# Attention on one core: three PSUM banks for the scores and three for the maxima, reduced bank by bank

## The chip, the cores and the metric

One core of a Trainium2 chip runs the whole program. The metric is the device time of one execution in microseconds; it is measured as the median of several runs.

## The reference, cut to what matters

```python
x = x + relu(LN(x) @ w_self.T + (adj @ LN(x)[:, 0])[:, None] * w_neigh.sum(1))   # x: 2048 x 256
t = LN(x)                                          # then one transformer block on t
q, k, v = (t @ W + b).reshape(2048, 8, 32)         # 8 heads of 32
scores = einsum('qhd,khd->hqk', q, k) / sqrt(32)
attn = softmax(scores, axis=-1)                    # over 2048 keys
h = layernorm(t + einsum('hqk,khd->qhd', attn, v) @ Wo + bo)
out = x + gw * expert_ffn(h)                       # the best of 8 experts, 256 -> 1024 -> 256
```

The change touches the softmax alone: it needs each query's maximum over 2048 keys, and the exponentials of the scores minus that maximum.

## The kernel before, in words

The program has four phases: projections, attention (`phase_attend`), routing, experts. Attention works in 32 units `u`, one for each head and each group `c` of 512 queries (`GW`). Every score is computed twice. First as maxima pieces: `piece_of_maxima(u, j)` (L624) makes 128 queries x 512 keys in the tile `ps_m`, and VectorE reduces the rows (L748) into `max_part`; 16 pieces `j` make a unit. `join_maxima` (L755) folds them, TensorE turns the result (`turn_maxima`, L633), VectorE writes it as two f16 rows (`make_row`, L765 and L767), and SyncE's DMAs put these under the queries in `q_st`. Then as scores: L685 makes 128 keys x 512 queries in `ps_e`, with the maximum already subtracted by the extra rows, and ScalarE takes the exponential (L731) into `p_ring`, a ring of three groups of four tiles.

TensorE multiplies each group by the values (`values`, L642). GpSimd adds tiles in pairs (`add_pairs`, L601), and TensorE sums those (`sums`, L655). ScalarE copies both results out (`copy_values`, `copy_sums`); TensorE adds them over column tiles (`over_column_tiles`, L664), and VectorE divides (`normalise`, L772 and L776).

All orders are written out by hand, an instruction list for each engine, with semaphores between them. In unit `u` TensorE issues for `j` from 0 to 15: score `j` of `u`, maxima piece `j` of unit `u + 2`, and behind them at `j` = 1 the last `values` of the unit before; at 5, 9 and 13 one `values`; at 5 and 13 one `sums`; at 8 the turn for `u + 1` and the column tiles of `u - 1`. The turn waits for `d_copied`, which ScalarE's `copy_sums` raises after exponential 6. ScalarE's list is 16 exponentials, with the copy of the values after 2, the copy of the sums after 6, and a weight conversion (L722) after 7. VectorE's list is the reduces of unit `u + 2`, with `make_row(u + 1)` after pieces 6 and 7 and `normalise(u - 1)` after pieces 8 and 9. GpSimd's list is two additions, a weight subtraction, two additions, a weight scaling. Units 0 and 1 get their maxima ahead of the loop, where nothing else runs; units 30 and 31 have no maxima to make for later ones.

The eight PSUM banks (2 KB, 512 f32 columns each) are: `ps_m`, two tiles of two banks; `ps_e`, two of one; `ps_o` and `ps_d`.

Of the kernel before, what the change touches and what calls it, by code (L numbers as in the profile page):

```python
# [8 lines left out]
ALU = mybir.AluOpType  # L9
# [458 lines left out]
def phase_attend(nc, T, dr):  # L468
# [1 line left out]
    UNITS = H * NG  # L470
    QW = 3 * HD
    QM = QW + 2
    PAIRS = NT // 2
    GROUPS = NT // KG
    RING = 3

    with ExitStack() as ctx:
        def sb(name, shape, dt=F32):
            return ctx.enter_context(nc.sbuf_tensor(name, shape, dt))

        def ps(name, shape):
            return ctx.enter_context(nc.psum_tensor(name, shape, F32))
# [7 lines left out]
        p_ring = sb("p_ring", [P, RING, KG, GW])  # L490
        pair_sum = sb("pair_sum", [P, 2, 2, GW])
        stage = sb("stage", [P, FF])
        max_part = sb("max_part", [P, PAIRS])
        max_col = sb("max_col", [P, GT])
        max_row = sb("max_row", [GT, 2, P], F16)
        ones = sb("ones_b", [P, HD])
        add_up = sb("add_up", [P, HD])
        od_raw = sb("od_raw", [P, GT, 2, P])
        inv, o_unit = sb("inv", [P, P]), T["o_unit"]
        ps_m = [ps(f"ps_m{n}", [P, 2, 512]) for n in range(2)]  # L500
        ps_e = [ps(f"ps_e{n}", [P, 512]) for n in range(2)]
        ps_o, ps_d = ps("ps_o", [P, 512]), ps("ps_d", [P, 512])
        ps_s, ps_r = ps_d[:, 0:2 * P], ps_d[0:GT, 2 * P:3 * P]

        q_in = [sem(f"q_in{c}") for c in range(NG)]
        row_in = [sem(f"row_in{c}") for c in range(NG)]
        k_in, k_const = sem("k_in"), sem("k_const")
        pair_done, pair_max = sem("pair_done"), sem("pair_max")
        max_ready, max_turned, row_hi, row_ready = sem("max_ready"), sem("max_turned"), sem("row_hi"), sem("row_ready")
        scores_done, probs_ready = sem("scores_done"), sem("probs_ready")  # L510
        values_done, pairs_added, sums_done = sem("values_done"), sem("pairs_added"), sem("sums_done")
# [103 lines left out]
        @block.tensor  # L615
        def _(pe):
            def piece_of_maxima(u, j):
                head, c, n = u // NG, u % NG, PAIRS * u + j // 2
                if j == 0:
                    pe.wait_ge(q_in[c], 48 * (head + 1))  # L620
                    pe.wait_ge(k_in, 48 * (head + 1))
                if j % 2 == 0 and n >= 2:
                    pe.wait_ge(pair_max, n - 1)
                m = nc.tensor.matmul(ps_m[j // 2 % 2][:, j % 2, :], q_st[0:QW, c, (j // NG) * P:(j // NG + 1) * P],  # L624
                                     k_st[0:QW, head % 2, (j % NG) * GW:(j % NG + 1) * GW], start=True, stop=True)
                if j % 2:
                    m.then_inc(pair_done, 1)

            def turn_maxima(u):
                pe.wait_ge(max_ready, u + 1)  # L630
                if u >= 2:
                    pe.wait_ge(d_copied, u - 1)
                nc.tensor.transpose(ps_r, max_col[:, :], ident[:, :]).then_inc(max_turned, 1)  # L633

            def values(u, g):

                n = GROUPS * u + g
                pe.wait_ge(probs_ready, KG * (n + 1))
                if g == 0 and u:
                    pe.wait_ge(o_copied, u)  # L640
                for i in range(KG):
                    m = nc.tensor.matmul(ps_o[i * HD:(i + 1) * HD, :], v_all[:, KG * g + i, u // NG, :],  # L642
                                         p_ring[:, n % RING, i, :],
                                         start=g == 0, stop=g == GROUPS - 1, skip_group_check=True)
                m.then_inc(values_done, 1)

            def sums(u, half):

                if half == 0:
                    if u:  # L650
                        pe.wait_ge(o_normed, u)
                    pe.wait_ge(row_ready, min(u + 2, UNITS))
                pe.wait_ge(pairs_added, GROUPS * u + 2 * half + 2)
                for i in range(KG):
                    m = nc.tensor.matmul(ps_d[i * HD:(i + 1) * HD, :], ones[:, :], pair_sum[:, i // 2, i % 2, :],  # L655
                                         start=half == 0, stop=half == 1, skip_group_check=True)
                m.then_inc(sums_done, 1)

            def over_column_tiles(u):

                pe.wait_ge(o_copied, u + 1)
                pe.wait_ge(d_copied, u + 1)
                for g in range(GT):
                    m = nc.tensor.matmul(ps_s[g * HD:(g + 1) * HD, :], add_up[:, :],  # L664
                                         od_raw[:, g, :, :].rearrange("p a q -> p (a q)"),
                                         start=True, stop=True, skip_group_check=True)
                m.then_inc(added_up, 1)

            for j in range(NT):
                piece_of_maxima(0, j)  # L670
            turn_maxima(0)
            for j in range(NT):
                piece_of_maxima(1, j)
            pe.wait_ge(k_const, 1)
            pe.wait_ge(ones_ready, 1)
            pe.wait_ge(add_ready, 1)
            for u in range(UNITS):
                head, c = u // NG, u % NG
                for j in range(NT):
                    n = NT * u + j  # L680
                    if j == 0:
                        pe.wait_ge(row_in[c], 32 * (head + 1))
                    if n >= 2:
                        pe.wait_ge(probs_ready, n - 1)
                    nc.tensor.matmul(ps_e[j % 2][:, :], k_st[0:QM, head % 2, j * P:(j + 1) * P], q_st[0:QM, c, :],  # L685
                                     start=True, stop=True).then_inc(scores_done, 1)
                    if u + 2 < UNITS:
                        piece_of_maxima(u + 2, j)
                    if j == 1 and u:
                        values(u - 1, GROUPS - 1)  # L690
                    if j in (5, 9, 13):
                        values(u, j // KG - 1)
                    if j == 5 and u:
                        sums(u - 1, 1)
                    if j == 13:
                        sums(u, 0)
                    if j == 8:
                        if u + 1 < UNITS:
                            turn_maxima(u + 1)
                        if u:  # L700
                            over_column_tiles(u - 1)
            values(UNITS - 1, GROUPS - 1)
            sums(UNITS - 1, 1)
            over_column_tiles(UNITS - 1)

        @block.scalar
        def _(act):
# [16 lines left out]
            for u in range(UNITS):  # L724
                for j in range(NT):
                    n = GROUPS * u + j // KG
                    act.wait_ge(scores_done, NT * u + j + 1)
                    if j % KG == 0 and n >= RING:
                        act.wait_ge(values_done, n - RING + 1)
                        act.wait_ge(pairs_added, n - RING + 1)  # L730
                    nc.scalar.activation(p_ring[:, n % RING, j % KG, :], ps_e[j % 2][:, :], ACT.Exp,  # L731
                                         scale=SCALE / MS).then_inc(probs_ready, 1)
                    if j == 2 and u:
                        copy_values(u - 1)
                    if j == 6 and u:
                        copy_sums(u - 1)
                    if j == 7:
                        weights_hi(u)
# [2 lines left out]

        @block.vector
        def _(dve):
            def reduce_pair(u, i):
                if i == 0 and u:
                    dve.wait_ge(max_ready, u)
                dve.wait_ge(pair_done, PAIRS * u + i + 1)
                nc.vector.tensor_reduce(max_part[:, i:i + 1], ps_m[i % 2][:, :, :].rearrange("p a k -> p (a k)"), AX.X,  # L748
                                        ALU.max).then_inc(pair_max, 1)

            def join_maxima(u):
                dve.wait_ge(pair_max, PAIRS * (u + 1))
                if u:
                    dve.wait_ge(max_turned, u)
                nc.vector.tensor_reduce(max_col[:, :], max_part[:, :].rearrange("p (q a) -> p q a", q=GT), AX.X,  # L755
                                        ALU.max).then_inc(max_ready, 1)
# [21 lines left out]
            nc.vector.tensor_reduce(add_up[:, :], ident[:, :].rearrange("p (g d) -> p d g", d=HD), AX.X,  # L778
                                    ALU.add).then_inc(add_ready, 1)
            for u in range(2):  # L780
                for i in range(PAIRS):
                    reduce_pair(u, i)
                join_maxima(u)
                if u == 0:
                    make_row(0)
            for u in range(UNITS):
                for i in range(PAIRS):
                    if u + 2 < UNITS:
                        reduce_pair(u + 2, i)
                    if i == 3 and u + 1 < UNITS:  # L790
                        make_row(u + 1)
                    if i == 4 and u:
                        normalise(u - 1)
                if u + 2 < UNITS:
                    join_maxima(u + 2)
# [606 lines left out]
```

## Time and profile before

| | us |
|---|---|
| median of 3 runs (869.27 to 870.70) | 870.03 |
| the profiled execution | 867.81 |
| its span | 866.1 |
| TensorE busy in the span | 747.4 |
| VectorE busy | 566.3 |
| GpSimd busy | 528.6 |
| ScalarE busy | 463.3 |
| 256 reduces of the maxima (L748), 1219 ns each | 308.8 |
| 512 exponentials (L731), 600 ns each | 285.3 |

The span runs from the first to the last instruction of one profiled execution; the execution's own time is a little longer. An engine's busy time is the union of its instructions. Matmuls overlap in the records, so busy TensorE time isn't TensorE at its peak. The attention loop runs from about 141.6 us to 642.9 us.

### The profile page before, as it was taken

The page shows a single profiled execution, that of the slowest core. Times are in us where ns is not written, and L with a number is a line of the kernel's source. Part 1 is how long each engine was busy: PE and PEld are TensorE (multiplying, and loading weights), DVE is VectorE, ACT ScalarE, POOL GpSimd, SP SyncE. Part 2 cuts the span into 40 slices and gives each one's busy share as a digit, 9 for nine tenths or more (in the row PEclk, how much of TensorE's full clock was granted, in tenths as well). Part 3 has the DMA queues.
Part 4 walks back from the last instruction along what each step waited for, and adds up shares of the span by engine and source line. Part 5 has one row for each costly group of instructions (what it writes and reads, how often), then busy time and mean ns, then how long its engine had stood idle before and what let it go on. Part 6 is the DMA issues. An engine that isn't in the chain of part 4 may idle for free. (4 is left out here: it accounts for less than half of the span.)

```text
span 866.1 us, 14545 instructions
## 1 busy us (share of the span) xinstructions
PE 747.4 (86%) x5083; PEld 336.7 (39%) x5083; DVE 566.3 (65%) x919; ACT 463.3 (53%) x935; POOL 528.6 (61%) x380
## 2 busy tenths in 40 slices
PE   3699848999999999999999999999756836999996
PEld 1477611222222222222222222222115636988885
DVE  5999338767777677776777767777016653656553
ACT  1577503666766667666666667666720104444442
POOL 2278732778878788787887878878845211333332
PEclk9699976999999999999999999999968758999998
DMA  9786432211212112121111211211116226676660
GB/s 332 310 273 218 139 108 37 80 33 36 80 33 66 50 36 80 33 63 53 35 63 51 60 37 53 63 33 51 32 49 207 67 46 242 240 262 240 234 248 17
DMA packets 64695, 95.07 MB, mean 110 GB/s; under 512 B 11884, under 2 KB 51760, under 8 KB 62448
## 3 DMA queue, kind: packets, MB, share of 16 engines
q1 hardware_dynamic: 61680, 86.00, 30.0%
q0 software_dynamic: 2944, 8.14, 3.3%
q8 instruction: 42, 0.69, 0.3%
q14 instruction: 29, 0.24, 0.1%
HBM read 55.24 MB, written 15.61 MB: 82 GB/s over the span
## 5 line engine op out<-in xcount | busy, mean ns | idle before, releaser
L731 ACT ACTIVATE p_ring<-ps_e 128x512 f32<-128x512 f32 x512 | 285.3, 600 | 186.1 <-PE ps_e L685 183.9
L748 DVE TENSOR_REDUCE max_part<-ps_m 128x1 f32<-128x1024 f32 x256 | 308.8, 1219 | 115.5 <-PE ps_m L624 114.3
L601 POOL TENSOR_TENSOR pair_sum<-p_ring 128x1024 f32<-128x1024 f32 x128 | 298.6, 2352 | 112.9 <-PE ps_d L655 94.4
L685 PE MATMUL ps_e<-q_st,k_st 98*128 98x512 f16 x512 | 197.2, 387 | 22.2 <-ACT p_ring L731 15.1
L624 PE MATMUL ps_m<-k_st,q_st 96*128 96x512 f16 x512 | 199.6, 397 | 10.9 <-DMA q_st<-qh_scratch 8.5
L685 PEld LDWEIGHTS ps_e<-q_st,k_st 98*128 98x128 f16 x512 | 48.9, 96 | 251.9 <-ACT p_ring L731 165.6
L642 PE MATMUL ps_o<-p_ring,v_all 128*32 128x512 f32 x1024 | 136.4, 605 | 1.0 <-ACT p_ring L731 1.0
L1276 ACT ACTIVATE hid<-ps_h,b_b 128x128 f32<-128x128 f32 x184 | 52.5, 370 | 71.5 <-DVE b_b L1294 49.9
L1189 POOL DMA_INDIRECT out<-out_b,to_row x23 | 25.4, 1105 | 94.2 <-DVE out_b L1318 92.6
L655 PE MATMUL ps_d<-pair_sum,ones_b 128*32 128x512 f32 x512 | 67.5, 599 | 2.3 <-POOL pair_sum L601 2.3
L624 PEld LDWEIGHTS ps_m<-k_st,q_st 96*128 96x128 f16 x512 | 49.8, 99 | 40.6 <-DVE max_part L748 13.6
L1214 PE MATMUL ps_h<-th,w1h_b 128*128 128x128 f16 x368 | 51.1, 221 | 6.4 <-DVE tl L1288 3.9
L1214 PE MATMUL ps_h<-tl,w1h_b 128*128 128x128 f16 x368 | 51.2, 221 | 0.0
L1214 PE MATMUL ps_h<-th,w1l_b 128*128 128x128 f16 x368 | 51.2, 221 | 0.0
L1220 PE MATMUL ps_y<-w2h,hid_l 128*128 x184 | 50.2, 273 | 0.0
L1220 PE MATMUL ps_y<-w2h,hid_h 128*128 x184 | 50.2, 273 | 0.0
L1220 PE MATMUL ps_y<-w2l,hid_h 128*128 x184 | 50.2, 273 | 0.0
L772 DVE RECIPROCAL inv<-ps_d 128x128 f32<-128x128 f32 x32 | 30.0, 936 | 25.0 <-PE ps_d L664 25.0
L642 PEld LDWEIGHTS ps_o<-p_ring,v_all 128*32 128x32 f32 x1024 | 20.1, 108 | 54.0 <-ACT p_ring L731 27.5
L1303 DVE TENSOR_SCALAR hid_h<-hid 128x512 f16<-128x512 f32 x46 | 19.5, 423 | 31.5 <-ACT hid L1276 30.3
L1183 POOL DMA_INDIRECT tok<-hx_scratch,from_row x23 | 22.6, 982 | 28.0 <-POOLq L818 21.3
L286 DVE CUSTOM_DVE_ANT_0 junk_v<-adj_b,xn 128x2048 f32<-128x2048 int32 x16 | 36.6, 2286 | 4.6 <-issue 4.0
(186 smaller groups left out, 982.8 us busy)
## 6 DMA issues: line engine op xcount, KB each, us to landing
adj_b<-in_adj SPq DMA_DIRECT2D x16, 1024.0 KB, 7.1
stage<-in_W SPq DMA_DIRECT2D x32, 512.0 KB, 4.0
w1h_b<-w1h SPq DMA_DIRECT2D x23, 512.0 KB
w1l_b<-w1l SPq DMA_DIRECT2D x23, 512.0 KB
k_st<-kh_scratch SPq DMA_DIRECT2D x24, 128.0 KB, 2.6
q_st<-qh_scratch SPq DMA_DIRECT2D x96, 32.0 KB, 2.4
x_all<-in_x SPq DMA_DIRECT2D x4, 512.0 KB, 5.7
kh_scratch<-qk SPq DMA_DIRECT2D x32, 64.0 KB, 3.3
```

Of the source, the lines that this page charges most:

```text
L286: nc.vector.tensor_tensor_reduce(out=junk_v[:, :], in0=adj_b[:, t % RING, :], in1=xn0[:, :], scale=1.0, scalar=0.0, op0=ALU.mult, op1=ALU.add,
L601: nc.gpsimd.tensor_tensor(pair_sum[:, g % 2, :, :], tiles[:, 0:2, :], tiles[:, 2:4, :], ALU.add).then_inc(pairs_added, 1)
L624: m = nc.tensor.matmul(ps_m[j // 2 % 2][:, j % 2, :], q_st[0:QW, c, (j // NG) * P:(j // NG + 1) * P], k_st[0:QW, head % 2, (j % NG) * GW:( ...
L642: m = nc.tensor.matmul(ps_o[i * HD:(i + 1) * HD, :], v_all[:, KG * g + i, u // NG, :], p_ring[:, n % RING, i, :], start=g == 0, stop=g == ...
L655: m = nc.tensor.matmul(ps_d[i * HD:(i + 1) * HD, :], ones[:, :], pair_sum[:, i // 2, i % 2, :], start=half == 0, stop=half == 1, skip_grou ...
L685: nc.tensor.matmul(ps_e[j % 2][:, :], k_st[0:QM, head % 2, j * P:(j + 1) * P], q_st[0:QM, c, :], start=True, stop=True).then_inc(scores_do ...
L731: nc.scalar.activation(p_ring[:, n % RING, j % KG, :], ps_e[j % 2][:, :], ACT.Exp, scale=SCALE / MS).then_inc(probs_ready, 1)
L748: nc.vector.tensor_reduce(max_part[:, i:i + 1], ps_m[i % 2][:, :, :].rearrange("p a k -> p (a k)"), AX.X, ALU.max).then_inc(pair_max, 1)
L772: nc.vector.reciprocal(inv[:, :], ps_s[:, P:2 * P]).then_inc(inv_ready, 1)
L1214: return nc.tensor.matmul(ps_h[f // HALF][:, (f % HALF) * P:(f % HALF + 1) * P], w1_b[w][:, s % 2, kc, f * P:(f + 1) * P], x[:, s % 2, kc ...
L1220: return nc.tensor.matmul(ps_y[s % 2][:, 0:D], hid16[x][:, s % KEPT, f * P:(f + 1) * P], T[w][:, bass.ds(e, 1), f, :].rearrange("p a d -> ...
L1276: last = nc.scalar.activation(hid[:, f, :], ps_h[half][:, (f % HALF) * P:(f % HALF + 1) * P], ACT.Gelu_apprx_tanh, bias=b1_b[:, s % 2, f:f ...
```

## The change

`ps_m` becomes three tiles of one bank instead of two tiles of two banks, and `ps_e` three tiles instead of two; the tile is chosen by the running number modulo 3. The reduce takes one piece of 512 columns, so there are 16 in a unit instead of 8, and `max_part` has 16 columns. Each maxima piece waits for the reduce three pieces back and signals its own end; each score waits for the exponential three tiles back. `make_row` and `normalise` stand at the same places of VectorE's list: behind pieces 7 and 9.

```diff
-    PAIRS = NT // 2
+    BANKS = 3
-        max_part = sb("max_part", [P, PAIRS])
+        max_part = sb("max_part", [P, NT])
-        ps_m = [ps(f"ps_m{n}", [P, 2, 512]) for n in range(2)]
-        ps_e = [ps(f"ps_e{n}", [P, 512]) for n in range(2)]
+        ps_m, ps_e = ([ps(f"ps_{w}{n}", [P, 512]) for n in range(BANKS)] for w in "me")
...
-                if j % 2 == 0 and n >= 2:
-                    pe.wait_ge(pair_max, n - 1)
-                m = nc.tensor.matmul(ps_m[j // 2 % 2][:, j % 2, :], q_st[0:QW, c, (j // NG) * P:(j // NG + 1) * P],
-                                     k_st[0:QW, head % 2, (j % NG) * GW:(j % NG + 1) * GW], start=True, stop=True)
-                if j % 2:
-                    m.then_inc(pair_done, 1)
+                if n >= BANKS:
+                    pe.wait_ge(piece_max, n - BANKS + 1)
+                nc.tensor.matmul(ps_m[n % BANKS][:, :], q_st[0:QW, c, (j // NG) * P:(j // NG + 1) * P],
+                                 k_st[0:QW, head % 2, (j % NG) * GW:(j % NG + 1) * GW], start=True,
+                                 stop=True).then_inc(piece_done, 1)
...
-                    if n >= 2:
-                        pe.wait_ge(probs_ready, n - 1)
-                    nc.tensor.matmul(ps_e[j % 2][:, :], k_st[0:QM, head % 2, j * P:(j + 1) * P], q_st[0:QM, c, :],
+                    if n >= BANKS:
+                        pe.wait_ge(probs_ready, n - BANKS + 1)
+                    nc.tensor.matmul(ps_e[n % BANKS][:, :], k_st[0:QM, head % 2, j * P:(j + 1) * P], q_st[0:QM, c, :],
...
-                nc.vector.tensor_reduce(max_part[:, i:i + 1], ps_m[i % 2][:, :, :].rearrange("p a k -> p (a k)"), AX.X,
-                                        ALU.max).then_inc(pair_max, 1)
+                nc.vector.tensor_reduce(max_part[:, j:j + 1], ps_m[n % BANKS][:, :], AX.X, ALU.max).then_inc(piece_max, 1)
...
-                for i in range(PAIRS):
+                for j in range(NT):
                     if u + 2 < UNITS:
-                        reduce_pair(u + 2, i)
-                    if i == 3 and u + 1 < UNITS:
+                        reduce_piece(u + 2, j)
+                    if j == 7 and u + 1 < UNITS:
                         make_row(u + 1)
-                    if i == 4 and u:
+                    if j == 9 and u:
                         normalise(u - 1)
```

## Rows read from the trace of the kernel before

**Rows 1.** The timeline of TensorE in one unit: start us, us, instruction.

```profile
301.28 0.39 PE L685 MATMUL ps_e<-q_st,k_st 98*128 98x512 f16 x1
...
302.36 0.39 PE L685 MATMUL ps_e<-q_st,k_st 98*128 98x512 f16 x1
...
302.94 0.27 PE L633 MATMUL ps_d<-ident,max_col 128*4 128x128 f32 x1
...
303.71 0.39 PE L685 MATMUL ps_e<-q_st,k_st 98*128 98x512 f16 x1
303.94 0.38 PE L624 MATMUL ps_m<-k_st,q_st 96*128 96x512 f16 x1
304.25 1.07 PE L642 MATMUL ps_o<-p_ring,v_all 128*32 128x512 f32 x8
305.25 0.39 PE L685 MATMUL ps_e<-q_st,k_st 98*128 98x512 f16 x1
305.47 0.38 PE L624 MATMUL ps_m<-k_st,q_st 96*128 96x512 f16 x1
305.69 0.38 PE L685 MATMUL ps_e<-q_st,k_st 98*128 98x512 f16 x1
...
309.21 0.39 PE L685 MATMUL ps_e<-q_st,k_st 98*128 98x512 f16 x1
...
310.37 0.38 PE L685 MATMUL ps_e<-q_st,k_st 98*128 98x512 f16 x1
...
314.39 0.39 PE L685 MATMUL ps_e<-q_st,k_st 98*128 98x512 f16 x1 [0.37 <-ACT p_ring L731]
...
314.93 1.06 PE L642 MATMUL ps_o<-p_ring,v_all 128*32 128x512 f32 x8
...
316.78 0.39 PE L685 MATMUL ps_e<-q_st,k_st 98*128 98x512 f16 x1
```

**Rows 2.** Busy time of each engine over 29 units, in us.

```profile
161.76:610.89 449.13, 431.09 (x2580) 105.22 (x2576) 326.59 (x374) 303.94 (x551) 360.66 (x174) 1.00 0.17 50
```

**Rows 3.** The waits between 200 and 500 us: total us, times, longest us.

```profile
PEld ps_e L685 <- ACT p_ring L731: 98.2, 171, 0.9
...
DVE max_part L748 <- PE ps_m L624: 71.0, 78, 1.6
```

**Rows 4.** The timeline of ScalarE in the same unit.

```profile
301.71 0.60 ACT L731 ACTIVATE p_ring<-ps_e 128x512 f32<-128x512 f32 x1 [1.80 <-PE ps_e L685]
302.20 0.59 ACT L717 ACTIVATE od_raw<-ps_d 128x512 f32<-128x512 f32 x1
302.68 0.60 ACT L731 ACTIVATE p_ring<-ps_e 128x512 f32<-128x512 f32 x1
```

**Rows 5.** The timeline of VectorE in the same unit.

```profile
302.36 1.22 DVE L748 TENSOR_REDUCE max_part<-ps_m 128x1 f32<-128x1024 f32 x1 [1.60 <-PE ps_m L624]
303.90 0.28 DVE L765 TENSOR_SCALAR max_row<-ps_d 4x128 f16<-4x128 f32 x1 [0.32 <-PE ps_d L664]
...
304.42 1.20 DVE L748 TENSOR_REDUCE max_part<-ps_m 128x1 f32<-128x1024 f32 x1
305.55 0.94 DVE L772 RECIPROCAL inv<-ps_d 128x128 f32<-128x128 f32 x1
...
306.73 2.35 DVE L748 TENSOR_REDUCE max_part<-ps_m 128x1 f32<-128x1024 f32 x2
```

**Rows 6.** The timeline of VectorE near 16 us: two products of 512 columns.

```profile
15.80 1.29 DVE L274 TENSOR_TENSOR junk_v<-ident,col 128x512 f32<-128x512 f32 x2
```

**Rows 7.** The timeline of GpSimd in the same unit.

```profile
309.45 4.67 POOL L601 TENSOR_TENSOR pair_sum<-p_ring 128x1024 f32<-128x1024 f32 x2 [1.15 <-PE ps_d L655]
```

**Rows 8.** The timeline of VectorE in the first unit of maxima.

```profile
122.68 9.42 DVE L748 TENSOR_REDUCE max_part<-ps_m 128x1 f32<-128x1024 f32 x8 [4.82 <-PE ps_m L624]
```

**Rows 9.** The timeline of TensorE in the last two units.

```profile
610.89 0.60 PE L685 MATMUL ps_e<-q_st,k_st 98*128 98x512 f16 x2
...
625.49 0.60 PE L685 MATMUL ps_e<-q_st,k_st 98*128 98x512 f16 x2
```

More of the change, by code:

```diff
@@ L507, in phase_attend @@
         k_in, k_const = sem("k_in"), sem("k_const")
-        pair_done, pair_max = sem("pair_done"), sem("pair_max")
+        piece_done, piece_max = sem("piece_done"), sem("piece_max")
         max_ready, max_turned, row_hi, row_ready = sem("max_ready"), sem("max_turned"), sem("row_hi"), sem("row_ready")
@@ L617, in piece_of_maxima @@
             def piece_of_maxima(u, j):
-                head, c, n = u // NG, u % NG, PAIRS * u + j // 2
+                head, c, n = u // NG, u % NG, NT * u + j
                 if j == 0:
@@ L730, in _ @@
                         act.wait_ge(pairs_added, n - RING + 1)
-                    nc.scalar.activation(p_ring[:, n % RING, j % KG, :], ps_e[j % 2][:, :], ACT.Exp,
+                    nc.scalar.activation(p_ring[:, n % RING, j % KG, :], ps_e[(NT * u + j) % BANKS][:, :], ACT.Exp,
                                          scale=SCALE / MS).then_inc(probs_ready, 1)
@@ L743, in _, with reduce_piece @@
         def _(dve):
-            def reduce_pair(u, i):
-                if i == 0 and u:
+            def reduce_piece(u, j):
+                if j == 0 and u:
                     dve.wait_ge(max_ready, u)
-                dve.wait_ge(pair_done, PAIRS * u + i + 1)
-                nc.vector.tensor_reduce(max_part[:, i:i + 1], ps_m[i % 2][:, :, :].rearrange("p a k -> p (a k)"), AX.X,
-                                        ALU.max).then_inc(pair_max, 1)
+                n = NT * u + j
+                dve.wait_ge(piece_done, n + 1)
+                nc.vector.tensor_reduce(max_part[:, j:j + 1], ps_m[n % BANKS][:, :], AX.X, ALU.max).then_inc(piece_max, 1)
             def join_maxima(u):
-                dve.wait_ge(pair_max, PAIRS * (u + 1))
+                dve.wait_ge(piece_max, NT * (u + 1))
                 if u:
@@ L780, in _ @@
             for u in range(2):
-                for i in range(PAIRS):
-                    reduce_pair(u, i)
+                for j in range(NT):
+                    reduce_piece(u, j)
                 join_maxima(u)
@@ L786, in _ @@
             for u in range(UNITS):
-                for i in range(PAIRS):
+                for j in range(NT):
                     if u + 2 < UNITS:
-                        reduce_pair(u + 2, i)
-                    if i == 3 and u + 1 < UNITS:
+                        reduce_piece(u + 2, j)
+                    if j == 7 and u + 1 < UNITS:
                         make_row(u + 1)
-                    if i == 4 and u:
+                    if j == 9 and u:
                         normalise(u - 1)
```

## The prediction, made before the changed kernel was run

> **What bounds the kernel now.** I first read the totals of the steady stretch. One (head, query group) unit takes 15.50 us, from the first score matmul behind one `sums` to the same one a unit later [rows 1]; between 161.76 and 610.89 us lie 29 units, 449.13 us, so 15.49 us each. In that stretch [rows 2] TensorE is busy 431.09 of 449.13 us at full granted clock, GpSimd 360.66, VectorE 326.59, ScalarE 303.94. TensorE's figure looks like a wall, but matmul records overlap, so a small stall leaves no idle time in it. Second, therefore, the starts of the matmuls in one unit [rows 1], a clock with its zero at 301.28:
>
> - score to its maxima piece 0.23 and on to the next score 0.22, so 0.445 a piece; maxima piece to `values` 0.31 (0.09 more than to a score); `values` to score 1.00; `values` plus `sums` 1.85; turn of the maxima plus column tiles 0.77 (302.94 to 303.71).
> - Without stalls a unit is 16 x 0.445 + 2 x 1.09 + 2 x (0.09 + 1.85) + 0.77 = 13.95 us, call it 13.93 from the unrounded starts. So about 1.56 us of 15.50 are stalls.
>
> Where they are is seen by setting the starts against 0.445: score 8 is 0.19 late (302.36), the turn 0.13 (302.94), score 12 0.19 (306.32, against 305.69 + 0.445), score 13 0.05, score 0 of the next unit 0.28 (310.37, against 309.21 + 2 x 0.445 = 310.10), scores 4 and 5 together 0.72 (314.39 is score 5; from 310.37 it would be 0.89 + 1.09 + 3 x 0.445 later). The sum is 1.56. Third, the waits [rows 3]: the weight loads of the scores wait for ScalarE's exponentials, VectorE waits for TensorE. The mechanism is in the ScalarE rows [rows 4]: the exponential starts 0.43 after its score (301.28 to 301.71), and the score two tiles later starts 0.65 after the exponential's start (301.71 to 302.36). A ring of two thus costs 1.08 us per two tiles where TensorE needs 0.89. VectorE has slack: it is the TensorE and ScalarE exchange over two `ps_e` banks that sets the unit.
>
> **The change, part by part.** (1) A score waits for the exponential three tiles back. (2) A maxima piece waits for the reduce three pieces back; before, pieces 2i and 2i+1 waited for pair i-2, so up to four pieces were in flight. (3) VectorE does 16 reduces of 512 columns a unit instead of 8 of 1024. (4) 16 waits and 16 increments on TensorE instead of 8 each.
>
> Price of (3). The 1024-wide reduce takes 1.22, and in a row of two it comes every 1.13 (2.35 for two) [rows 5]. The trace has no 512-wide reduce from PSUM; the nearest row is the 512-wide product of SBUF tiles, two in 1.29, so about 0.69 each, one every 0.60 [rows 6]. I take 0.69 and 0.60, since halving 1024 elements at about 1.04 ns an element (1.22 less 0.69 over 512) gives the same. Below, no fixed part at all: half of each, 0.61 and 0.57. Above, no overlap with the next one: 0.69 and 0.69. So two small reduces cost 1.20 where one large cost 1.13, and VectorE's unit grows by 0.5: 16 x 0.60 + join 0.28 + `make_row` 0.52 + `normalise` 1.18 = 11.6 us, under 15.
>
> Of the 1.13 of the wide reduce 1024 x 1.04 ns = 1.06 goes with the columns, so the rows put what each reduce pays again at 0.07. The Trainium skill (VectorE: DVE Perf Modes, the section on the TRN2 errata) has 120 cycles beside one per element from PSUM at 0.96 GHz, so 0.66 for 512 columns, and says that many small tiles pay it each time. By this rule an estimate of the gain in the sum below would fall by 2 x 0.06 us a unit, to about 6.5 us in all. No run so far shows which.
>
> Price of (4): scores already carry a wait each and follow in 0.22 when it is met, so nothing; above, score 0, which has an extra wait for its row, starts 0.09 after its release instead of 0 to 0.01, which bounds it at 0.09 a unit. I take 0.05.
>
> Price of (1) and (2), by walking the unit with the intervals above, zero at score 6:
> - Scores 6, 7, 8 at 0, 0.45, 0.89. Score 8 no longer stalls, but the turn behind it waits for ScalarE's copy of the sums (`d_copied`), which comes after exponential 6: copy at 0.92 to 1.51 [rows 4], turn at 1.66 as before. Score 9 stays at 2.43. This part gains nothing.
> - Scores 10 to 13 at 3.97, 4.41, 4.86, 5.30: exponential 10, at 4.40, frees its bank at 5.05, and no score waits. Maxima piece 13 could go at 5.52.
> - VectorE: `make_row` waits for the column tiles (2.62), takes 0.52, reduces 8 and 9 at 3.14 and 3.74, `normalise` at 4.33 for 1.18 (305.55 to 306.73) [rows 5], reduce 10 at 5.51. It ends at 6.19. Piece 13 needs it: with 0.06 to wake, 6.25. That is a new stall of 0.73 on TensorE, behind which `values` and `sums` queue. Before, pieces 12 and 13 needed only pair (8, 9), done ahead of `normalise`.
> - `values` at 6.56, score 14 at 8.41 (before 309.21, so 7.93), score 0 at 9.30 (the 0.05 of (4) is added at the end), score 1 at 9.75, its piece at 9.97 (its bank is free at 9.80: piece 14 at 8.63, reduce 0.42 later, as 302.36 stands to the piece at 301.95 [rows 5], 0.69, and 0.06), `values` at 10.28, score 2 at 11.28. Exponential 2 at 11.71, the copy of the values at 12.20, exponential 3 at 12.68, ready for TensorE at 13.33; scores 4 and 5 go at 12.17 and 12.61 with no stall, and `values` of group 0 waits for exponential 3 by 0.19. Before it started at 13.65 (314.93). Then 1.85: score 6 at 15.18.
> - GpSimd: its two additions take 4.67 and begin 0.24 behind score 14 (309.21 to 309.45) [rows 7]; they end at 13.3, and the next `sums` is at 14.2. It isn't the bound. The row DMAs follow `make_row`, which doesn't move.
>
> So of 1.56 us of stalls there stay 0.33 at the turn and 0.19 at `values`, and 0.73 come new at piece 13: 15.18, with (4) 15.23, a gain of 0.27 us a unit. Over 29 units that is 7.8 us.
>
> The rest: the first unit has neither copy nor `normalise`, and loses stalls of about 1.2 us until score 6 of the second. The two units of maxima ahead of the loop run at VectorE's pace, 8 reduces in 9.42 [rows 8]; 16 x 0.60 + 0.09 is 9.7, but the first starts one matmul (0.43 here) sooner: plus 0.2 at most. The last two units have no maxima and are ScalarE's exchange alone, 14.60 us long (610.89 to 625.49) [rows 9]; the same walk with three banks gives 13.7, so 0.9 here and about 0.3 up to the last `sums`. The sum is 7.8 + 1.2 + 0.9 + 0.3 - 0.2 = 10.0 us. The profiled execution took 867.81 (its span 866.1), so it would be 857.8; the median of the runs is 2.2 above that execution, and against it I predict 860.0 us.
>
> **The range of this case.** With the low price of (3) reduce 10 ends 2 x 0.03 + 0.08 = 0.14 sooner, the unit is 15.04; with the high one and 0.09 for (4) it is 15.18 + 2 x 0.09 + 0.09 = 15.45, and the maxima ahead of the loop cost 2 x (11.1 - 0.4 - 9.4) = 2.6 instead of 0.2. Over 29 units the gain is 13.3 or 1.2, with the rest 2.2 or -0.2: 854.5 to 869.0.
>
> **Rivals.**
> - TensorE's own order is left: piece 13 doesn't stall, because reduce 10 is done by 5.46. Then the unit is 13.93 + 0.33 + 0.19 = 14.45, 1.05 x 29 + 2.2 = 32.6 us less, 837 us. For it: VectorE idles some 70 us in the waits [rows 3] and could catch up. Against it: the chain `make_row`, two reduces, `normalise`, reduce is in order on one engine and is 0.73 too long, five times what the low price takes off. Chance 0.10. The Trainium skill (Perfetto Trace Analysis, Matmuls) would have matmul groups rotate through different banks so that the evacuation overlaps, and by this rule the third bank brings all of this.
> - Slower: the small reduce costs much more than the rows say. The place is the same chain, with two intervals and one duration in it. Each 0.01 on all of them is 0.03 a unit; the main gain is used up at 0.09 more, all of it at about 0.12, a reduce of 0.81 every 0.72. At 0.84 every 0.75, piece 13 goes at 6.70 and the unit is 15.68, 0.18 over today's: 29 x 0.18 + about 1 for the maxima ahead of the loop, less 2.2, gives 874 us. For it: no such reduce is in the trace. Against it: two shapes agree on 0.69. Chance 0.14.
> - No change: the semaphores of (4) cost some 0.02 each on TensorE, 16 x 0.02 = 0.32 a unit, and eat the gain; 870 us, 868.3 to 871.7. For it: score 0 shows 0.09 for two waits. Against it: the 0.22 interval of all the others. That the third score bank alone does little is already in the walk. Chance 0.13.
>
> Forecast 0.63. This kernel's measurement can tell about 0.2%, 1.7 us, from no change. Faster: 0.63 + 0.10, and 0.01 of the third case: 0.74; same 0.12; slower 0.14. Leaving out the slower case and a good half of the first rival, the range is 850 to 869.
>
> **What would show it.** Right: reduces of about 0.69 us; a wait of `ps_m` for VectorE of about 0.7 us once a unit, at piece 13; the turn still 1.66 us behind score 6; score 0 with at most 0.1 of stall; a unit of about 15.2 us; last units of about 13.7. Wrong: reduces of 0.8 or more, or waits of `ps_m` at other pieces, since pieces 1 and 5 of the next unit clear their banks by only 0.17 us and a slower VectorE would hold those too; or no wait of `ps_m` at all, and a unit under 14.6.

## The result, and the profile after

| kernel | median, us | ratio to before (95% interval) |
|---|---|---|
| before, 4 runs | 870.37 | |
| changed, 4 runs | 855.56 | 0.984 (0.981 to 0.987) |
| changed, measured again, 6 runs | 856.87 | 0.986 (0.983 to 0.988) |

860.0 us was predicted, in a range of 850 to 869. The change makes the kernel faster by 1.4 to 1.6%. The first medians differ by 14.8 us and those of the second measurement by 10.9 (867.79, measured beside it, and 856.87); the two profiled executions differ by 10.4 us (867.81 and 857.44). Single executions of one kernel lie up to 5 us from their median, in one case 5.7, so differences between medians and between single executions aren't the same number. The steady unit is the better place to read: its median is 15.18 us in both traces of the changed kernel, and single units of the steady stretch are at most 0.09 longer.

First four groups of the changed kernel's profile: the two costliest, the maxima pieces and the scores.

```profile
L747 DVE TENSOR_REDUCE max_part<-ps_m 128x1 f32<-128x512 f32 x512 | 322.1, 682 | 82.1 <-PE ps_m L623 80.0
L729 ACT ACTIVATE p_ring<-ps_e 128x512 f32<-128x512 f32 x512 | 275.9, 607 | 184.9 <-PE ps_e L683 184.8
...
L623 PE MATMUL ps_m<-k_st,q_st 96*128 96x512 f16 x512 | 202.8, 398 | 25.5 <-DVE max_part L747 17.1
L683 PE MATMUL ps_e<-q_st,k_st 98*128 98x512 f16 x512 | 194.9, 386 | 1.3 <-ACT p_ring L729 1.3
```

The small reduce takes 682 ns; the prediction took 0.69 us from a product on SBUF. TensorE's idle time has moved from the scores, which waited for ScalarE, to the maxima pieces, which wait for VectorE. The row of the scores before was

```profile
L685 PE MATMUL ps_e<-q_st,k_st 98*128 98x512 f16 x512 | 197.2, 387 | 22.2 <-ACT p_ring L731 15.1
```

Next the timeline of TensorE in one unit of the changed kernel, which answers to [rows 1].

```profile
299.48 0.39 PE L683 MATMUL ps_e<-q_st,k_st 98*128 98x512 f16 x1
...
300.36 0.38 PE L683 MATMUL ps_e<-q_st,k_st 98*128 98x512 f16 x1
...
301.13 0.27 PE L631 MATMUL ps_d<-ident,max_col 128*4 128x128 f32 x1 [0.17 <-ACT od_raw L715]
...
301.91 0.39 PE L683 MATMUL ps_e<-q_st,k_st 98*128 98x512 f16 x1
...
304.76 0.38 PE L683 MATMUL ps_e<-q_st,k_st 98*128 98x512 f16 x1
305.73 0.39 PE L623 MATMUL ps_m<-k_st,q_st 96*128 96x512 f16 x1 [0.59 <-DVE max_part L747]
306.05 1.06 PE L640 MATMUL ps_o<-p_ring,v_all 128*32 128x512 f32 x8
...
307.91 0.39 PE L683 MATMUL ps_e<-q_st,k_st 98*128 98x512 f16 x1
...
308.79 0.38 PE L683 MATMUL ps_e<-q_st,k_st 98*128 98x512 f16 x1
...
309.75 1.07 PE L640 MATMUL ps_o<-p_ring,v_all 128*32 128x512 f32 x8
310.75 0.39 PE L683 MATMUL ps_e<-q_st,k_st 98*128 98x512 f16 x1
...
312.81 1.07 PE L640 MATMUL ps_o<-p_ring,v_all 128*32 128x512 f32 x8
...
314.66 0.39 PE L683 MATMUL ps_e<-q_st,k_st 98*128 98x512 f16 x1
```

Count from 299.48, score 6, and set each start beside the walk:

| event | predicted | measured |
|---|---|---|
| score 8 | 0.89 | 0.88 |
| turn | 1.66 | 1.65 |
| score 9 | 2.43 | 2.43 |
| score 13 | 5.30 | 5.28 |
| maxima piece 13 | 6.25 | 6.25 |
| score 14 | 8.41 | 8.43 |
| score 0 | 9.30, later with (4) | 9.31 |
| `values` after score 1 | 10.28 | 10.27 |
| `values` of group 0 | 13.33 | 13.33 |
| next score 6 | 15.18, with (4) 15.23 | 15.18 |

Piece 13 waits 0.75 us behind its score's interval (305.73 against 304.76 + 0.22); the bracket shows only 0.59, as the record of the matmul ahead runs on. Between 200 and 500 us TensorE's matmuls of the maxima wait for VectorE once a unit:

```profile
PE ps_m L623 <- DVE max_part L747: 11.2, 19, 0.6
```

The weight loads of pieces 1 and 5 wait for VectorE as well, 0.19 us each in this unit, but their matmuls start 0.21 and 0.22 behind their scores (309.23 to 309.44, 312.07 to 312.29), as those without a wait do. VectorE in the same unit shows why, and answers to [rows 5].

```profile
302.10 0.28 DVE L763 TENSOR_SCALAR max_row<-ps_d 4x128 f16<-4x128 f32 x1 [0.68 <-PE ps_d L631]
302.41 0.28 DVE L765 SCALAR_TENSOR_TENSOR max_row<-ps_d,max_row 4x128 f16<-4x128 f32 x1
302.62 1.27 DVE L747 TENSOR_REDUCE max_part<-ps_m 128x1 f32<-128x512 f32 x2
303.81 0.94 DVE L770 RECIPROCAL inv<-ps_d 128x128 f32<-128x128 f32 x1
304.79 0.29 DVE L774 TENSOR_TENSOR o_unit_t<-ps_d,inv 128x128 f32<-128x128 f32 x1
304.99 2.47 DVE L747 TENSOR_REDUCE max_part<-ps_m 128x1 f32<-128x512 f32 x4
```

Reduce 10 is the first of the four at 304.99. It ends at 305.67, and piece 13 starts at 305.73. A row of four takes 2.47, so one comes every 0.60 ((2.47 - 0.68) / 3). The busy times over 29 units answer to [rows 2]:

```profile
162.74:602.93 440.19, 413.23 (x2580) 118.55 (x2576) 338.87 (x603) 295.12 (x551) 360.57 (x174) 1.00 0.17 51
```

449.13 us have become 440.19, and VectorE's busy time has grown by 12.3 us, 0.42 a unit; the prediction's terms give 0.56 (16 x 0.60 less 8 x 1.13), which it wrote as 0.5.

### The profile page after: what moved, and what is told of

Its sections match the earlier page's. It is cut to its first block and busy times, and to the rows that moved or that the text cites. A ratio compares the mean times of both kernels' runs of the same rounds, so it can differ in the third digit from the quotient of the medians.

```text
span 855.7 us, 14801 instructions
## 1 busy us (share of the span) xinstructions
PE 732.0 (86%) x5083; PEld 352.7 (41%) x5083; DVE 579.9 (68%) x1175; ACT 454.0 (53%) x935; POOL 528.5 (62%) x380
## 5 line engine op out<-in xcount | busy, mean ns | idle before, releaser
L747 DVE TENSOR_REDUCE max_part<-ps_m 128x1 f32<-128x512 f32 x512 | 322.1, 682 | 82.1 <-PE ps_m L623 80.0
L729 ACT ACTIVATE p_ring<-ps_e 128x512 f32<-128x512 f32 x512 | 275.9, 607 | 184.9 <-PE ps_e L683 184.8
L623 PE MATMUL ps_m<-k_st,q_st 96*128 96x512 f16 x512 | 202.8, 398 | 25.5 <-DVE max_part L747 17.1
L683 PE MATMUL ps_e<-q_st,k_st 98*128 98x512 f16 x512 | 194.9, 386 | 1.3 <-ACT p_ring L729 1.3
```

The costliest lines, as they stand in the source:

```text
L623: nc.tensor.matmul(ps_m[n % BANKS][:, :], q_st[0:QW, c, (j // NG) * P:(j // NG + 1) * P], k_st[0:QW, head % 2, (j % NG) * GW:(j % NG + 1) ...
L683: nc.tensor.matmul(ps_e[n % BANKS][:, :], k_st[0:QM, head % 2, j * P:(j + 1) * P], q_st[0:QM, c, :], start=True, stop=True).then_inc(score ...
L729: nc.scalar.activation(p_ring[:, n % RING, j % KG, :], ps_e[(NT * u + j) % BANKS][:, :], ACT.Exp, scale=SCALE / MS).then_inc(probs_ready, 1)
L747: nc.vector.tensor_reduce(max_part[:, j:j + 1], ps_m[n % BANKS][:, :], AX.X, ALU.max).then_inc(piece_max, 1)
```

## The experiments

The theory of the prediction is that three stalls of TensorE are left or made in the changed kernel, and that each can be taken away or made longer alone: 0.33 at the turn, 0.73 at piece 13, 0.19 at `values` of group 0. The rival theories are named with each run. "Unit" below is the interval between two turns of the maxima (L631, or the line that it has there) in the steady stretch.

**The changed kernel again.** No edit.

> The changed kernel once more, unaltered, in more rounds beside the kernel before. The two profiled executions differ by 10.4 us (867.81 and 857.44), the two medians by 14.8. Theory A (the walk: 15.49 to 15.18 us a unit, 29 units, and some 2 us at both ends, is the whole effect): the gain is 10 to 12 us, a ratio of 0.987 to 0.989, and the 14.8 was scatter of four executions. Theory B (something that the two traces don't show gains another 4 us): the ratio stays at 0.982 to 0.985.

Measured: 856.87 us, 0.986 (0.983 to 0.988), unit 15.18. Of A and B neither is excluded by the ratio, which puts the gain at about 12.4 us with 2 to either side; the medians differ by 10.9. By the unit, and by the stages below, 11.3 us are accounted for within attention, so nothing asks for the 4 us of B.

**Small reduces alone, two score banks, four single maxima banks.**

```diff
-    BANKS = 3
+    EB, MB = 2, 4
```

with `EB` in place of `BANKS` for `ps_e`, and `MB` for `ps_m`, in the tiles, the waits and the moduli.

> The small reduces alone: two banks for scores as before, four single banks for the maxima pieces, each reduced by itself. Theory A (the two score banks set the unit before, and 16 small reduces hide in VectorE's idle time while piece 13 waits only for reduce 9): a unit of 15.4 to 15.5 us and no wait of a maxima piece for VectorE in the steady units, 869 to 872 us, the same as before. Rival (the small reduces or their added waits cost on the path): over 874 us. Rival (the small reduces, which free banks earlier, are themselves the gain): under 866.

Measured: 867.42 us, 0.999 (0.997 to 1.002), unit 15.50. The waits between 200 and 500 us show no maxima piece waiting for VectorE, and the scores waiting for ScalarE as before:

```profile
PEld ps_e L683 <- ACT p_ring L729: 99.6, 175, 0.9
ACT p_ring L729 <- PE ps_e L683: 96.7, 78, 1.8
```

So (3) and (4) cost the steady unit nothing while the ring of maxima is deep enough; both rivals fall.

**Two score banks, three maxima banks.** The same edit with `EB, MB = 2, 3`; one PSUM bank isn't used.

> Two banks for scores, three single banks for the maxima: the ring of maxima loses depth, the scores gain none. Theory A: score 13 at 5.53 after score 6, piece 13 could go at 5.76 but waits for reduce 10, which ends at 6.19, so 6.25: a stall of 0.49 us a unit at piece 13, the unit 15.9 to 16.0 us, 882 to 886 us. Rival (VectorE's slack of 4 us a unit lets it catch up and depth doesn't matter): 869 to 872 us.

Measured: 880.20 us, 1.015 (1.012 to 1.017), unit 16.01. The unit is 0.02 over what was worked out (15.50 + 0.49); the time is 2 us under the range that was given, which was made from a before of 870 while before ran at 867.79 beside it. The shallower ring alone costs 0.51 us a unit, and piece 13 shows it (the start of an idle interval in brackets is again shorter than the delay):

```profile
310.74 0.39 PE L623 MATMUL ps_m<-k_st,q_st 96*128 96x512 f16 x1 [0.34 <-DVE max_part L747]
```

From 16.01 the third score bank brings 0.83: to 15.18. Taken in this order, the change is a good half and a bad half, 0.83 gained by the scores' bank and 0.51 lost with the fourth maxima bank. The two parts depend on each other, since earlier scores make piece 13 wait longer: 0.49 was worked out for its stall with two score banks, and it is 0.75 with three.

**`normalise` behind reduce 10.**

```diff
-                    if j == 9 and u:
+                    if j == 10 and u:
                         normalise(u - 1)
```

> The changed kernel with one edit: normalise stands behind reduce 10 instead of reduce 9 in VectorE's order. Theory A (piece 13 waits for reduce 10, and that one for normalise): reduce 10 ends at 5.3 after score 6, piece 13 goes at 5.52 without a wait, the sums wait for nothing (normalise ends at 6.4, they are due at 6.7), and the unit falls from 15.18 to about 14.45 us: 21 us less than the changed kernel, about 835 us. Rival (VectorE is too slow as a whole, or another wait takes the place, the sums on o_normed first of all): the unit stays over 14.9 and the time over 848 us.

Measured: 834.54 us, 0.960 (0.958 to 0.963), unit 14.43. VectorE's order in one unit of it:

```profile
307.65 1.27 DVE L747 TENSOR_REDUCE max_part<-ps_m 128x1 f32<-128x512 f32 x2
309.11 0.69 DVE L747 TENSOR_REDUCE max_part<-ps_m 128x1 f32<-128x512 f32 x1 [0.20 <-PE ps_m L623]
309.72 0.95 DVE L770 RECIPROCAL inv<-ps_d 128x128 f32<-128x128 f32 x1
```

and TensorE's pieces 12 and 13 with what follows, which go in their own intervals:

```profile
309.57 0.38 PE L623 MATMUL ps_m<-k_st,q_st 96*128 96x512 f16 x1
309.79 0.38 PE L683 MATMUL ps_e<-q_st,k_st 98*128 98x512 f16 x1
310.01 0.38 PE L623 MATMUL ps_m<-k_st,q_st 96*128 96x512 f16 x1
310.32 1.07 PE L640 MATMUL ps_o<-p_ring,v_all 128*32 128x512 f32 x8
```

The whole 0.75 us is gone, by the place of one step (`normalise`, two instructions) in a list. VectorE does the same work.

**The two copies of ScalarE one exponential earlier.**

```diff
-                    if j == 2 and u:
+                    if j == 1 and u:
                         copy_values(u - 1)
-                    if j == 6 and u:
+                    if j == 5 and u:
                         copy_sums(u - 1)
```

> The changed kernel with ScalarE's two copies one exponential earlier: the values after exponential 1 instead of 2, the sums after 5 instead of 6; normalise stays behind reduce 9. Theory A (the turn waits 0.33 us for the copy of the sums and with it the whole chain of make_row, two reduces, normalise, reduce 10; values of group 0 wait 0.19 for exponential 3, which is behind the copy of the values): both go, the wait at piece 13 stays at 0.73, since its chain moves with the turn, and the unit falls from 15.18 to about 14.66 us, the time by 15 to about 841 us. Rival (the copies come to wait themselves and delay the exponentials behind them): 850 us or more.

Measured: 837.21 us, 0.966 (0.963 to 0.969), unit 14.65. The unit is as expected (14.66); the time is 4 us lower than worked out from it. The profiled executions show where: 19.9 us less than the changed kernel (837.52 against 857.44), of which 15.4 are in 29 units, 1.9 in the rest of the loop (from its first score to the last column tiles it takes 470.5 instead of 487.8), and 2.6 in phases that the edit doesn't touch. Piece 13 still stalls, now behind an earlier turn:

```profile
309.49 0.27 PE L631 MATMUL ps_d<-ident,max_col 128*4 128x128 f32 x1
...
314.09 0.39 PE L623 MATMUL ps_m<-k_st,q_st 96*128 96x512 f16 x1 [0.59 <-DVE max_part L747]
```

The distance from turn to piece 13 is 4.60 us here and 4.60 in the changed kernel (301.13 to 305.73): the chain hangs on the turn.

**The copy of the sums alone.** The second half of that edit.

> The changed kernel with the copy of the sums alone behind exponential 5 instead of 6; the copy of the values stays behind exponential 2. Theory A: the turn's 0.33 goes, the chain of VectorE moves up with it and the wait at piece 13 stays 0.73, the wait of values for exponential 3 stays 0.19: a unit of 14.85 us, 9 to 10 us less than the changed kernel, about 847 us. Rival (the wait at piece 13 isn't tied to the turn, and takes back what the turn gives): 15.18 us and 856 us as before the edit.

Measured: 846.88 us, 0.974 (0.970 to 0.978), unit 14.85. So the turn's stall is worth 0.33. The one at `values` is worth 0.20 by difference (14.85 to 14.65); its copy wasn't moved alone.

**Both: `normalise` behind reduce 10 and both copies earlier.**

> Both edits: normalise behind reduce 10 and the two copies one exponential earlier. Theory A (the three stalls 0.33, 0.73 and 0.19 are independent and are all that is left): TensorE's own order, a unit of about 13.95 us, 820 us. Rival (GpSimd, 12.6 us of work a unit plus its waits for the sums and for the staged weights, or the sums waiting for o_normed, now sets the unit): 14.2 us or more a unit, 828 us or more.

Measured: 814.99 us, 0.940 (0.937 to 0.943), unit 13.89; the unit is theory A's to 0.06, and the rival falls. The three stalls add up: 0.75 + 0.33 + 0.20 = 1.28, and the unit fell by 1.29. The median is 5 us lower than given, the profiled execution (818.91) 1 us. This is the fastest version of the study, 6.0% under the kernel before and 4.7% under the changed one (0.940 by 0.986). Its unit is TensorE's own order, which the prediction put at 13.93: between 200 and 500 us the busy times are

```profile
200.00:500.00 300.00, 300.00 (x1926) 88.75 (x1923) 256.76 (x454) 220.19 (x411) 269.05 (x130) 1.00 0.19 59
```

TensorE has no gap in its records, and GpSimd, at 269 of 300 us, is next.

**One more instruction in VectorE's chain.** This run and the next two add an idle instruction that writes a tile nobody reads.

```diff
                     if j == 7 and u + 1 < UNITS:
                         make_row(u + 1)
+                        nc.vector.tensor_tensor(spare[:, :], ident[:, :], ident[:, :], ALU.mult)
```

> The changed kernel with one idle product of 128 columns (SBUF to SBUF, of no use to the result) behind make_row in VectorE's order; such a one delays the next instruction by about 0.20 us. It doubles no other wait. Theory A (reduce 10 sets piece 13 and nothing on VectorE gives the 0.2 back): the wait at piece 13 grows from 0.73 to about 0.93, the unit from 15.18 to 15.38 us, the time by about 6 us to 862 us; this is also what reduces dearer by 0.07 each would have done. Rival (VectorE's idle time absorbs it): 15.18 us and 856 us.

Measured: 914.43 us, 1.055 (1.050 to 1.059), unit 17.05. Both expectations were far off, because the instruction wasn't 0.2 us long. GpSimd and VectorE in one unit:

```profile
301.46 4.68 POOL L601 TENSOR_TENSOR pair_sum<-p_ring 128x1024 f32<-128x1024 f32 x2 [1.09 <-PE ps_d L654]
306.10 2.17 POOL L609 TENSOR_TENSOR w1l<-stage,w1h 128x1024 f16<-128x1024 f32 x1
```

```profile
304.15 0.28 DVE L766 SCALAR_TENSOR_TENSOR max_row<-ps_d,max_row 4x128 f16<-4x128 f32 x1
304.36 1.93 DVE L791 TENSOR_TENSOR spare_b<-ident 128x128 f32<-128x128 f32 x1
306.21 1.28 DVE L748 TENSOR_REDUCE max_part<-ps_m 128x1 f32<-128x512 f32 x2
```

The product ends at 306.29, just behind GpSimd's second addition (301.46 + 4.68 = 306.14). The next instruction starts 1.85 after it, and the unit is longer by 1.87 (17.05 against 15.18): the path is one to one, and only the price was wrong. Two runs separate the reasons.

**A reduce at that place instead of the product**, with one SBUF source:

```diff
+                        nc.vector.tensor_reduce(spare[:, 0:1], ident[:, :], AX.X, ALU.max)
```

> The changed kernel with one idle reduce of 128 columns, one SBUF source, at the place where the idle product of the run before stood (behind make_row). That product took 1.93 us instead of 0.29 and ended 0.15 after GpSimd's addition. Theory A (the product, with two SBUF sources, was held until GpSimd's instruction ended; reduce 10 sets piece 13 one to one): this reduce isn't held, takes about 0.29 and delays reduces 8 to 10 by about 0.20: a unit of about 15.38 us, 862 us. Rival (any VectorE instruction on SBUF is held there): a unit near 17 us and over 900 us. Rival (VectorE's idle time absorbs 0.2): 15.18 us and 856 us.

Measured: 861.72 us, 0.993 (0.990 to 0.995), unit 15.38. The rows behind `make_row`:

```profile
302.16 0.26 DVE L791 TENSOR_REDUCE spare_b<-ident 128x1 f32<-128x128 f32 x1
302.35 1.27 DVE L748 TENSOR_REDUCE max_part<-ps_m 128x1 f32<-128x512 f32 x2
```

It delays reduce 8 by 0.19, and the unit grows by 0.20. VectorE's idle time absorbs none of it.

**The product behind reduce 13**, where GpSimd waits for the sums:

```diff
+                    if j == 13 and u + 1 < UNITS:
+                        nc.vector.tensor_tensor(spare[:, :], ident[:, :], ident[:, :], ALU.mult)
```

> The changed kernel with the same idle product of 128 columns, two SBUF sources, behind reduce 13, where GpSimd waits for the sums (from 7.0 to 8.7 us after score 6) and VectorE has no work either. Theory A (only a running GpSimd instruction holds it, and there it isn't on the path): about 0.29 us each, a unit of 15.18 us, 856 us as without it. Rival (the product takes 1.9 us wherever it stands): reduces 14 and 15 come 1.3 us late or more, piece 1 of the next unit waits, and the unit grows to over 16 us.

Measured: 856.43 us, 0.989 (0.985 to 0.993), unit 15.19, median duration 282 ns.

```profile
301.87 2.48 DVE L748 TENSOR_REDUCE max_part<-ps_m 128x1 f32<-128x512 f32 x4
304.27 0.28 DVE L792 TENSOR_TENSOR spare_b<-ident 128x128 f32<-128x128 f32 x1
305.43 1.29 DVE L748 TENSOR_REDUCE max_part<-ps_m 128x1 f32<-128x512 f32 x2 [0.89 <-PE ps_m L624]
```

GpSimd is idle from 303.4 to 305.0 in this trace. The same product costs 0.28 us there and nothing on the path.

## Why the prediction was right, and where it was off

**The bound.** Right. Two score banks set the unit before: with the reduces small and four maxima banks it stays 15.50, and the third score bank takes 0.83 off a unit of 16.01.

**Price of (3).** Right: 0.682 long and one every 0.60, against 0.69 and 0.60. The working was weaker than it reads. The 1.04 ns an element was got from the 0.69 of the SBUF product, so halving the large reduce by it could only give 0.69 back, and "two shapes agree" is one row used twice. That a product from SBUF and a reduce from PSUM take the same was in part luck.

512 columns more cost 1.13 - 0.60 = 0.53 us, so of the 0.60 some 0.07 is paid by the instruction itself. The Trainium skill (VectorE: DVE Perf Modes, the section on the TRN2 errata) gives 120 cycles beside one per element from PSUM, an estimate of 0.66 us. By the trace that is near the duration of a single small reduce, 0.682, but not the interval in a row: four take 2.47, where it would be 0.68 + 3 x 0.66 = 2.66.

**Price of (4).** Mis-sized: 0.05 us a unit was put in for score 0, and it is nothing. Score 0 starts 0.88 behind score 14 (307.91 to 308.79), without stall. The 0.09 seen before followed a release by an exponential that came late; that the extra waits cost nothing when nothing is late is inferred from these two starts. This is 29 x 0.05 = 1.5 us of gain that the sum lacked.

**The walk of the unit.** Right to 0.02 us in each of its events, the new stall of 0.73 at piece 13 among them (measured 0.75). It was shown to be that stall, and no other, by moving `normalise` (0.75 off), by moving the turn (the piece moves with it) and by lengthening the chain by 0.19 and by 1.85 (the unit grows by 0.20 and 1.87).

**The parts outside the steady units.** Here the sizes were off, in both directions:

| stage, profiled executions | before, us | changed, us | gain | predicted |
|---|---|---|---|---|
| first maxima piece to score 6 of unit 1 | 40.15 | 39.92 | 0.23 | 1.0 |
| 29 units | 449.13 | 440.19 | 8.94 | 7.8 |
| score 6 of unit 30 to that of 31 | 14.60 | 13.64 | 0.96 | 0.9 |
| from there to the last column tiles | 14.98 | 13.79 | 1.19 | 0.3 |
| sum | | | 11.32 | 10.0 |

The surplus of 1.1 in the 29 units is the 1.5 of (4), less what rounding took. In the first stage the maxima ahead of the loop, put at a loss of 0.2 us, gained 0.24 (20.03 us to 19.79), and the first unit, put at a gain of 1.2, gained nothing; TensorE's clock, below, is the likely reason. The last stage's surplus goes with the clock: over its last `sums` matmuls the granted clock was at its lower level before (PEclk 0.50, 1.94 us) and at its upper one in the changed kernel (0.95, 1.06 us). The stretch of that group before (PEclk is the column behind the busy times), and the rows of the changed kernel:

```profile
637.70:639.70 2.00, 1.94 (x8) 0.20 (x8) 0.00 (x0) 0.00 (x0) 0.00 (x0) 0.50 0.00 0
```

```profile
628.49 1.06 PE L653 MATMUL ps_d<-pair_sum,ones_b 128*32 128x512 f32 x8 [2.32 <-POOL pair_sum L600]
630.36 1.08 PE L662 MATMUL ps_d<-od_raw,add_up 128*32 128x256 f32 x8 [0.81 <-ACT od_raw L715]
```

Over the traces of this study the group's record is 1.93 or 1.94 us in some, 1.06 or 1.07 in others and 1.69 in one (1.06 with two score and three maxima banks, 1.93 with `normalise` behind reduce 10). Both traces of the changed kernel have 1.06, and of the kernel before there is one; whether these 0.9 us belong to the change stays open. Ahead of attention the changed kernel's profiled execution was 1.2 us later, behind it 0.3 us shorter: 11.3 - 1.2 + 0.3 = 10.4, the difference of the executions.

**The sum.** 10.0 predicted; 10.4 between the profiled executions, and 10.9 and 14.8 between the two pairs of medians. The 11.3 us of the stages lie within the interval of the second ratio (10.4 to 14.5 us) and on the edge of the first one's (11.3 to 16.4), so no further gain is shown. The projections ahead of attention scatter too: the first maxima piece starts anywhere between 119.8 and 123.3 us in the traces of different kernels. One more term was mis-sized. The prediction added 2.2 us because the median lay that far above the profiled execution. Over 17 more executions of the kernel before, the median is 867.79, within 0.02 of the profiled execution, and the medians of the changed kernel lie 0.6 and 1.9 us under its first profiled one. Without that term the sum says 857.8, beside 857.44, 855.56 and 856.87.

**The rivals.** The slower one had the right place and sensitivity: 0.19 us more in the chain made the unit 0.20 longer, and the time 861.72. Its price wasn't paid, as the reduces took 0.682. The one in which piece 13 doesn't stall gave 837 us; with `normalise` one reduce later its condition is met (reduce 10 is done 5.29 behind score 6, and 5.46 was needed), and the kernel takes 834.54. So the rule on rotating banks (the Trainium skill, Perfetto Trace Analysis, Matmuls) gives its full gain only where the engine that empties the banks also comes to them in time. "No change" falls with the run of the small reduces alone.

## What to carry to other kernels

When a ring is re-cut, walk one period with the measured start-to-start intervals of every engine in order, and look for the first instruction that needs a buffer whose emptying stands behind unrelated work; that place, not the busy shares, sets the new period. An engine with a quarter of its time idle can still hold the others up, and the cure may be to move one step in its list: here that was worth more than the banks (0.75 us a unit against 0.32). TensorE was busy 96% of the time before the change while 10% of the unit was stalls, so read the distance between starts.

## What the runs showed of the hardware

**VectorE held by GpSimd.** The product of two SBUF tiles of 128 columns takes 0.28 us alone and 1.93 when GpSimd's addition of two SBUF tiles is running, and then ends 0.15 us after it; a reduce with one SBUF source at the same place takes 0.26, though GpSimd's addition runs there too (299.26 to 303.93 in that trace). The reduce differs from the product in kind and in its number of sources, so these runs alone don't say which of the two matters. The Trainium skill (SBUF — State Buffer, the section on the two separate sides) names the sources: a VectorE instruction with two SBUF inputs and a GpSimd instruction that reads SBUF exclude each other for a whole instruction. All of VectorE's instructions in the attention loop read PSUM or have one SBUF source, so it doesn't show in the kernels before and after. Whoever adds an SBUF product there pays for it in each unit, on the path.

**TensorE's clock in the first unit.** The granted clock is at its lower level (1.2 GHz) in the maxima units ahead of the loop in both kernels. Before, it rises at about 144.7 us, 3 us into the loop, and in the changed kernel at about 148.8, 6 us into it. First a stretch of the kernel before, then four of the changed one:

```profile
144.50:147.50 3.00, 2.96 (x17) 0.67 (x15) 2.74 (x3) 1.81 (x5) 1.96 (x1) 0.97 0.00 0
```

```profile
122.80:142.60 19.80, 18.39 (x33) 3.56 (x34) 18.60 (x33) 0.00 (x0) 1.05 (x1) 0.50 0.27 68
142.60:145.60 3.00, 3.00 (x8) 1.02 (x7) 2.93 (x7) 1.79 (x3) 0.00 (x0) 0.50 0.16 45
145.60:148.60 3.00, 3.00 (x10) 0.81 (x12) 2.52 (x4) 1.79 (x3) 2.08 (x1) 0.50 0.00 0
148.60:151.60 3.00, 3.00 (x21) 0.94 (x17) 1.67 (x5) 1.85 (x3) 0.96 (x2) 0.96 0.00 0
```

As an estimate, 3 us more at half the clock cost up to 1.5 us of matmul time, enough to use up the first unit's gain of 1.2. Why the rise comes later stays open. Ahead of the loop TensorE sent its matmuls in pairs before, and one at a time at VectorE's pace in the changed kernel, which suggests a reason. But with two score and three maxima banks that stretch is the same (19.79 us, lower level), and there the clock rises 3.2 us into the loop, as before; in the other kernels with small reduces it rises 4.6 to 6.4 us into it.
